# Building an edge list: the source product of the slot one-hots on ScalarE instead of GpSimd

### What is the reference?

```python
h = jnp.maximum(_layernorm(x, axis=-1), 0.0)
# first layer, on h:
ms = jnp.mean(jnp.square(x), axis=-1, keepdims=True)
x = x * jax.lax.rsqrt(ms + EPS) * rms_w
x = x @ W_down
loop = jnp.arange(n, dtype=edge_index.dtype)
src = jnp.concatenate([edge_index[0], loop])
dst = jnp.concatenate([edge_index[1], loop])
xl = (x @ Wl).reshape(n, H, D)
xr = (x @ Wr).reshape(n, H, D)
msg = xl[src] + xr[dst]
...
```

### What was edited?

The source product is taken from GpSimd's loop. ScalarE makes it with one activation for each column, scaled by that column's source numbers (now kept as 32-bit floats). ScalarE's four groups stand in each turn between the root of the mean square and the scaled copy `xd`. GpSimd keeps the target product; TensorE waits for both.

```diff
@@ gpsimd
                 pool.wait_ge(s_spot, g + 1)
-                nc.gpsimd.tensor_tensor(put_src[:, r, 0:n, :], in_slot[:, r, 0:n, :], src16[:, cut].unsqueeze(2).to_broadcast([P, n, P]), ALU.mult).then_inc(s_put, 1)
                 nc.gpsimd.tensor_tensor(put_dl[:, r, 0:n, :], in_slot[:, r, 0:n, :], dl16[:, cut].unsqueeze(2).to_broadcast([P, n, P]), ALU.mult).then_inc(s_put, 1)
@@ scalar
+            def put(g):
+                cs, r = GROUPS[g], g % RING
+                act.wait_ge(s_spot, g + 1)
+                for i, c in enumerate(cs):
+                    last = nc.scalar.activation(put_src[:, r, i, :], in_slot[:, r, i, :], ACT.Copy, scale=src_f[:, c:c + 1])
+                last.then_inc(s_putsrc, 1)
+
+            todo = 0
             st.scalar(act)
             for b in range(-1, NT + 3):
...
                     nc.scalar.activation(rroot[:, b:b + 1], meansq[:, b:b + 1], ACT.Sqrt).then_inc(s_rr, 1)
+                while todo < min(len(GROUPS), puts_by(b - 1, 3)):
+                    put(todo)
+                    todo += 1
                 if 0 <= b - 2 < NT:
...
+            while todo < len(GROUPS):
+                put(todo)
+                todo += 1
@@ vector
-                nc.vector.tensor_copy(src16[:, :], src[:, :])
+                nc.vector.tensor_copy(src_f[:, :], src[:, :])
@@ tensor
             def list_group(g):
-                pe.wait_ge(s_put, 2 * g + 2)
+                pe.wait_ge(s_put, g + 1)
+                pe.wait_ge(s_putsrc, g + 1)
```

More of the change, by code:

```diff
@@ L265, in nodes_phase @@
         sub_i, dl_i = sb("sub_i", [P, CA], I32), sb("dl_i", [P, CA], I32)
-        sub16, dl16, src16 = sb("sub16", [P, CA], F16), sb("dl16", [P, CA], F16), sb("src16", [P, CA], F16)
+        sub16, dl16, src_f = sb("sub16", [P, CA], F16), sb("dl16", [P, CA], F16), sb("src_f", [P, CA])
         live, row_i = sb("live", [P, 1]), sb("row_i", [P, 1], I32)
@@ L308, in nodes_phase @@
             "r_inside", "r_totals", "r_totals_copied", "r_sizes", "r_quads", "r_first", "r_places", "r_places_read"))
-        s_spot, s_put, s_listed, s_ones = sem("spots_ready"), sem("puts_ready"), sem("listed"), sem("ones_set")
+        s_spot, s_put, s_putsrc, s_listed, s_ones = sem("spots_ready"), sem("puts_ready"), sem("sources_put"), sem("listed"), sem("ones_set")
         xl_dram, xr_dram = t["xl"], t["xr"]
```

### What does the profiler show before the change?

How to read it: one execution, slowest core, us unless ns; L and a number is a source line. 1 busy time by engine, 2 the same in 40 slices (tenths; PEclk the granted TensorE clock), 3 DMA queues, 4 the chain that set the end, 5 groups by cost and what they waited for, 6 DMA issues and landing times. The chain is left out here.

```text
span 2879.8 us, 37090 instructions
## 1 busy us (share of the span) xinstructions
PE 2443.8 (85%) x13188; PEld 1910.7 (66%) x13188; DVE 1642.4 (57%) x2473; ACT 1027.5 (36%) x2038; POOL 1189.4 (41%) x1101
## 2 busy tenths in 40 slices
PE   2574666528689798899999999999999998989999
PEld 2564555404356477677888888888887777778887
DVE  7997999899721388243001144444445776667421
ACT  0332555434444553412112243344344444432310
POOL 0686777420272386000777534333334655500000
PEclk8687888759899899899999999999999999999999
DMA  3003555443454322342322355555555666555123
GB/s 103 1 28 89 148 147 148 84 112 101 133 135 142 97 70 64 141 155 85 100 78 83 111 179 171 167 172 165 168 164 160 185 193 184 182 201 205 34 88 130
DMA packets 203725, 367.24 MB, mean 128 GB/s; under 512 B 40347, under 2 KB 101522, under 8 KB 203414
## 3 DMA queue, kind: packets, MB, share of 16 engines
q1 hardware_dynamic: 147392, 223.46, 23.2%
q0 software_dynamic: 55072, 138.94, 18.0%
q10 hardware_dynamic: 1078, 2.47, 0.4%
HBM read 267.06 MB, written 96.18 MB: 126 GB/s over the span
## 5 line engine op out<-in xcount | busy, mean ns | idle before, releaser
L1915 PE MATMUL bank<-r_w_hi,r_hT_hi 128*128 128x512 f32 x1600 | 635.7, 397 | 11.2 <-DVE r_w_lo L1743 5.6
L1917 PE MATMUL bank<-r_w_hi,r_hT_lo 128*128 128x512 f32 x1600 | 627.1, 392 | 0.0
L1916 PE MATMUL bank<-r_w_lo,r_hT_hi 128*128 128x512 f32 x1600 | 627.0, 392 | 0.0
L1658 POOL DMA_INDIRECT r_got<-t_y,r_meta x392 | 399.3, 1018 | 481.8 <-PE bank L1885 333.9
L1787 DVE SCALAR_TENSOR_TENSOR r_got<-r_got,r_weigh,r_g_hi 128x512 fp32r<-128x512 f32 x392 | 277.4, 749 | 253.7 <-ACT r_g_hi L1693 252.7
L1915 PEld LDWEIGHTS bank<-r_w_hi,r_hT_hi 128*128 128x128 f32 x1600 | 303.0, 189 | 83.6 <-issue 12.6
L1917 PEld LDWEIGHTS bank<-r_w_hi,r_hT_lo 128*128 128x128 f32 x1600 | 302.8, 189 | 64.9
L1916 PEld LDWEIGHTS bank<-r_w_lo,r_hT_hi 128*128 128x128 f32 x1600 | 303.1, 189 | 60.6
L1296 POOL DMA_INDIRECT t_list<-rec,cell x160 | 216.8, 1355 | 283.7 <-issue 189.8
L1743 DVE TENSOR_TENSOR r_w_lo<-r_stage,r_w_hi 128x512 fp32r<-128x512 f32 x160 | 108.2, 692 | 393.0 <-ACT r_w_hi L1676 392.5
L1693 ACT ACTIVATE r_g_hi<-r_got,r_weigh 128x512 fp32r<-128x512 f32 x392 | 267.5, 719 | 181.3 <-DMA r_got<-t_y,r_meta 139.5
(11 more groups left out here) (397 smaller groups left out, 4377.6 us busy)
## 6 DMA issues: line engine op xcount, KB each, us to landing
t_y<-r_y SPq DMA_DIRECT2D x160, 256.0 KB, 2.3
r_stage<-in_L_gnn_weight_dram SPq DMA_DIRECT2D x128, 256.0 KB
t_tiles<-u_pairs SPq DMA_DIRECT2D x52, 320.0 KB, 2.5
a_c_in<-t_tiles SPq DMA_DIRECT2D x128, 130.0 KB
m_xrq<-t_xr SPq DMA_DIRECT2D x208, 64.0 KB
t_x<-x SPq DMA_DIRECT2D x20, 512.0 KB
t_counts<-a_c_out SPq DMA_DIRECT2D x64, 100.0 KB
q_p<-t_counts SPq DMA_DIRECT2D x10, 640.0 KB
```

Of the source, the lines that this page charges most:

```text
L1658: pool.indirect_dma_start(out=got[:, slot, :].bitcast(F32), out_offset=None, in_=t[f"y{f}"][:, :], in_offset=bass.IndirectOffsetOnAxis(ap= ...
L1915: nc.tensor.matmul(ps[s % 4][:, :], hT_hi[:, k, rows], w_hi[:, k, :], start=(k == 0), stop=False)
L1916: nc.tensor.matmul(ps[s % 4][:, :], hT_hi[:, k, rows], w_lo[:, k, :], start=False, stop=False)
L1917: last = nc.tensor.matmul(ps[s % 4][:, :], hT_lo[:, k, rows], w_hi[:, k, :], start=False, stop=(k == KD - 1))
```

### How fast was the old version?

| | |
|---|---|
| median time | 2877.66 us |
| the profiled execution: its time, its span | 2881.51 us, 2879.8 us |
| its mean granted TensorE clock | 0.925 of full speed |
| busy over the span: PE, DVE, ACT, POOL | 2443.8, 1642.4, 1027.5, 1189.4 us |
| 160 to 180 us: DVE, POOL, ACT busy | 19.86, 17.11, 8.74 us |
| L566 (mean square) of turn 1 and of turn 9 starts | 99.89, 214.18 us |
| GpSimd's L356 and L357, 43 of each | 65.1 and 64.7 us |
| last GpSimd product of the list starts | 238.25 us |

### What did the forecast say?

VectorE was taken as the bound before, ScalarE's chain after: turns 3 to 9 pay 12 to 14 us, the first turns give back 3 to 5, the drain costs about 2; +11 us, so 2889 us, range 2864 to 2903.

### Did it help?

Change in run time: +0.42%.

The changed kernel took 2896.38 us, the median of six (2890.47 to 2899.27), beside 2881.97 us for the kernel before (six, 2876.91 to 2888.09): a ratio of 1.0042, 95% interval 1.0024 to 1.0061, or 12 us more (7 to 18). It is slower, by about what was forecast.

A forecast was written before the change was run, and what follows sets the result against it.

The forecast's parts named there:

- VectorE bounds the turns before: In the list stretch, VectorE was taken as the bound: busy 19.86 of 20 us, turns 1 to 9 every 14.3 us.
- each colliding GpSimd product costs it 0.84 us: In VectorE's list one-hots: each GpSimd product costs up to 0.84 us; 43 of 86 go, 20 to 25 us less work.
- Sixteen copies take 4.6 us: In each ScalarE turn, ahead of xd: four activations take 1.14 us, so the sixteen copies take 4.6 us.
- ScalarE takes over from VectorE as the bound: In the list turns: ScalarE's chain grows from 12.2 to 16.7 us a turn and becomes the bound instead of VectorE.
- The waits for TensorE in that chain, 4.17 and 2.19 us, don't shrink: In ScalarE's chain from xd to xlt: 4.17 and 2.19 us of a turn are TensorE waits that don't shrink.
- the turn taken as undisturbed: The turn of the kernel before (164.03 to 176.20) from which ScalarE's chain was read as 12.2 us a turn.
- "about 2" was forecast: Turns 3 to 9: each was to pay about 2 us, 12 to 14 us in all.
- The first turns give back 3 to 5 us: First turns of the list phase: still bound by VectorE, they were to give back 3 to 5 us.
- the drain costs about 2: The drain of the list phase: seven more groups of copies in ScalarE's chain were to cost about 2 us.
- The sum is +11 us at the end of the phase: At the barrier ending the list phase: the terms sum to +11 us, which nothing behind it can hide.
- The way to the other side: In the list turns: copies shorter or overlapped, VectorE stays bound, its 20 us give 2858 us; faster by over 0.3%: 0.25.

### Why was the prediction right, and where a term was off?

The main cause: ScalarE runs its program in order, and the change puts 4.77 us of copies in each turn between the root of the mean square and xd, ScalarE's scaled copy out of the bank that TensorE's next product writes, so that this product waits for it. ScalarE's chain through TensorE (xd, the product, xd_hi as the high part of the turned xd, then xlt) thereby became longer than VectorE's work and set the turn: from turn 3 to turn 9 17.6 us on average instead of 14.5. The list was finished 17.7 us later, and the kernel took 2896.38 us, inside the forecast range and slower, as forecast. With the same copies moved directly behind xd the kernel took 2862.56 us, a ratio to the kernel before of 0.9935 (0.9912 to 0.9959), and the list was finished 31.0 us earlier.

Point by point:

- *VectorE bounds the turns before, and each colliding GpSimd product costs it 0.84 us; it would win 20 to 25 us.* Right. The slot one-hot takes 0.68 or 1.53 us and little between. The two one-hots of the list, slot and tile, keep VectorE busy for 114.6 us before. With GpSimd's source product left out alone they took 92.9 us, and the list was finished 23.7 us earlier; with the change they took 85.6 us, but that no longer set the time. The Trainium skill, "SBUF — State Buffer", section "Who interferes with whom", says that VectorE and GpSimd share one pair of ports as an exclusive lock. The trace agrees: the price is a whole wait of 0.85 us, not a share.
- *Sixteen copies take 4.6 us.* Right: 4.77. The instructions show 390 ns each but start every 0.3 us (4.77 over 16); the sum goes by the spacing. The Trainium skill, "ScalarE: Activation LUTs", section "What ACT_TABLE_LOAD costs", gives 186 ns, 0.833 ns a column and 93 ns for an operand per partition, and 93 ns of overlap between neighbours. That makes an estimate of 4.7 us for sixteen; the trace agrees.
- *ScalarE takes over from VectorE as the bound.* Right. VectorE waited for ScalarE's xd_hi 2.3 us before and 42.5 us after.
- *The waits for TensorE in that chain, 4.17 and 2.19 us, don't shrink.* The sum took them as unchanged, and this is the term that was mis-sized. The first became 6.0 to 6.9 us in turns 3 to 8, since TensorE now stands still ahead of the product and its granted clock is lower there (0.51 over the product of turn 4, and 0.55 to 0.65 from the product to xd_hi in these six turns, where an undisturbed turn of before had 1.00); the second became 1.74. One turn took 17.4 us against 16.7 forecast: 2.0 more in the first wait, 0.4 less in the second, and about 1 less because the turn taken as undisturbed held short waits for TensorE and VectorE (0.26 and 0.56 us) that were gone after. From turn 3 to turn 9 the roots of the mean square moved from 3.6 us early to 15.1 us late, 3.1 us a turn, where "about 2" was forecast. With matmuls into an unused bank keeping the clock up in six turns, the wait was 4.17 us again in four of them (in the other two the filling itself held up the product) and the list was finished 11.9 us earlier, 9.2 of them won from the first filled turn on. The trace of before had shown the longer wait too: 6.27, 5.68 and 6.87 us in three of the turns 3 to 9, at granted clocks of 0.61, 0.70 and 0.55 from the product to xd_hi, where the other four had 4.16 or 4.17 us at 1.00. The sum was built on the shortest turn alone.
- *The first turns give back 3 to 5 us, the drain costs about 2.* Right: 3.3 us at the start of turn 1, 5.0 at turn 2; 2.6 in the drain.
- *The sum is +11 us at the end of the phase, and nothing behind it hides that.* The list's +17.7 was under-forecast by the turns. Of it, 14.4 us stand between the medians and 12 in the ratio, whose interval reaches 18. That the time's +12 lies so near the forecast +11 is partly luck: the phase cost 6.7 us more than forecast, and less of it than forecast reached the end. The forecast of 2889 us also counts from 2877.66, the median of three; six runs put the kernel before at 2881.97. In the two traces the last of the loads of the residual for the last stage starts 13.5 us later (2655.2 against 2641.7 us), so some 4 us were made up in between; with runs of one kernel spread over 10 us, whether that is the change or chance stays open.
- *The way to the other side: copies that overlap TensorE's waits, VectorE stays the bound, 2858 us.* It did not come about where the copies were put. Once they stood directly behind xd the time came near it (2862.56 us), but not by VectorE's gain alone: the list was finished 13.3 us earlier than before, not the 23.7 that the product left out gave, and turns 3 to 9 still took 14.2 us against 14.5.

### What carries over to other kernels?

Work that is moved to an engine with idle time must be put into that idle time: in an engine that runs in order, the same change lost 17.7 us at the end of the phase with its copies ahead of a hand-over, and won 13.3 us with them directly behind it, in the wait that the hand-over starts. Against the kernel with the product simply left out, the copies cost 41.4 us in the first place and still 10.4 in the second: a good place hides much of the work, not all of it. Before adding to a chain, sum that chain over an ordinary turn, not over the best one, and ask of each wait in it whether it will hold: a TensorE that waits longer may come back at half the clock.

### What was not expected of the hardware?

- TensorE's granted clock fell over two stretches without work of 3.0 and 2.8 us with a burst of 0.9 us between them: 1.00 in the first and in the burst, 0.71 in the second, 0.51 in the product behind it. In the kernel before, the same product ran at 1.00 behind a wait of 1.6 us, and the stretches from the product to xd_hi behind waits of 4.60, 2.56 and 6.56 us had 0.61, 0.70 and 0.55. The Trainium skill, "TensorE: Matmul & The Clock Gate", section "What's actually happening", gives the two levels as 1.2 and 2.4 GHz, the lower one when the array has been idle; the rows agree: 0.51 is about half of 1.00, and the clock fell while TensorE had no work.
- Matmuls whose result nobody reads paid for themselves: with 60 of them in each of six turns the cast came 9.2 us nearer from the first of these turns on (268.4 to 256.5 us in all), and the kernel took 2883.09 us in place of 2896.38.
